# A graph network's front on one core: setup and input blocks as two stages, or merged into one

## The chip, the cores and the metric

The kernel runs on one core of a Trainium2 chip. The metric is the device time of one execution in microseconds (us). The core's engines run side by side, each through its own program in order, and meet through semaphores: PE (TensorE, matrix products and transposes), DVE (VectorE), ACT (ScalarE), POOL (GpSimd) and SP (SyncE, which here issues DMA transfers).

## The reference, cut to what matters

6250 nodes with 256 features, 106250 edges sorted by destination. The reference applies a pre-norm residual block with an equivariant convolution over the edges and then two graph attention layers; only its first step is touched by the change:

```
h       = relu(layernorm(x))                  # x: 6250 x 256, no affine part
h0, h1  = h[:, :64], h[:, 64:] as 64 x 3      # 64 scalars and 64 vectors per node
s0, s1  = h0 @ W_sc0 * z / 8,   h1 . W_sc1 * z / 8      # the convolution's own skip
g0, g1  = h0 @ W_lin1_0 * z / 8, h1 . W_lin1_1 * z / 8  # what the edges gather
x_skip  = x + sin(pi/8) * s                   # kept for the residual
# then: gather g over the edges, weight, sum by destination, two attention layers
```

z is one number per node. The kernel stores g as `h_rows` and `x_skip` in DRAM, in rows by node, and the convolution reads both.

## The kernel before, in words

`build` (line 1864) runs five stages in order, each a block that all engines leave together: `setup_stage`, `input_stage`, `conv_stage`, and `gat_stage` twice. The change touches the first two.

`setup_stage` (lines 160 to 457) loads edge lists and weights, and derives small tables. SP issues the loads, then the stores of the finished tables and their reload in another layout. POOL writes constants (identity, selectors, counters). DVE works through one serial list of small instructions: the counts of steps per group of edges (lines 351 to 373), places of nodes (376 to 389), the step table, three times for a third of the steps each (391 to 408), edge flags (411 to 424), scaled weights and four products for the attention terms (429 to 441), and block places once the table is back (443 to 455).

`input_stage` (565 to 702) works on 26 blocks of 256 nodes, as two tiles of 128 nodes with a node per partition. Per block: SP loads x into one of four buffers (590) and, by a second load of the same rows, into one of four skip buffers (595). DVE takes mean and variance (`moments`, 539), ACT the deviation (553), DVE its reciprocal and -mean/deviation (559, 562). ACT forms relu((x - mean)/deviation) in four pieces, 64 scalars and 192 vector components for each tile, the latter read with a step of three elements and written in planes (655, 657). PE transposes (686, four), ACT copies to SBUF (665), PE multiplies by the joined weights `lin1` into PSUM (698: 256 columns of g and 256 of s for each tile). DVE scales s by z and adds it to the skip buffer, both tiles (634, 636); ACT scales g by z into `rows` (673); SP stores both (600, 602). POOL clears the accumulators for the convolution in one instruction (615).

The order is set by `in_order`: in pass t every engine does its parts at fixed lags. DVE does scales of block t, statistics of t+1, skip of t-2; PE transposes t and then the products of t-1. So DVE's skip of t-2 comes two passes after the statistics on which the transposes ahead of these products rest. The passes are a hardware loop over four blocks at a time.

Of the kernel before, what the change touches and what calls it, by code (L numbers as in the profile page):

```python
# [18 lines left out]
F32 = mybir.dt.float32  # L19
# [5 lines left out]
P = 128  # L25
# [134 lines left out]
def setup_stage(nc, m):  # L160
    io = m.io
    with ExitStack() as ctx:
        def sb(name, shape, dt=F32):
            return ctx.enter_context(nc.sbuf_tensor(name, shape, dt))

        def sem(name):
            return m.sems.enter_context(nc.semaphore(name))

        free = [0]

        def part(parts, width, dt=F32):
            a = m.scratch[0:parts, free[0]:free[0] + width]
            free[0] += width
            assert free[0] <= SCRATCH
            return a if dt == F32 else a.bitcast(dt)

        ends = part(1, 2 * NG, I32)
# [4 lines left out]
        widest = part(1, NG)  # L182
        wide = part(1, NG)
        span = part(1, NG, I32)
        span7 = part(1, NG, I32)
        span5 = part(1, NG, I32)
        wins = part(1, NG)
        ones_row = part(1, NG)
        incl = part(1, NG)
# [5 lines left out]
        hit = part(VP, QV * NG)  # L195
        step = part(VP, QV * 7)
        step_i = part(VP, QV * 3, I32)
# [11 lines left out]
        att = part(P, 4 * D)  # L209
        att_w = part(P, 2 * D)  # L210
        ps_rows = ctx.enter_context(nc.psum_tensor("ps_rows", [P, 512], F32))
        ps_first = ctx.enter_context(nc.psum_tensor("ps_first", [P, 512], F32))

        s_ends = sem("su_ends")
        s_edges = sem("su_edges")
        s_dstrows = sem("su_dstrows")
        s_w = sem("su_weights")
        s_zero = sem("su_zeroed")
        s_pool = sem("su_pool")
        s_dve = sem("su_dve")  # L220
        s_first = sem("su_first_broadcast")
        s_bc = sem("su_rows_broadcast")
        s_tab = sem("su_table_stored")
        s_tabback = sem("su_table_loaded")
        s_flags = sem("su_flags_stored")

        loads = [0]
        block = ctx.enter_context(nc.Block())

        @block.sync  # L230
        def _(sp):
            sp.dma_start(ends, io["dst_ends"]).then_inc(s_ends, 16)
            sp.dma_start(first_i, io["dst_t"][0:1, :]).then_inc(s_ends, 16)
            sp.dma_start(last_i, io["dst_t"][P - 1:P, :]).then_inc(s_ends, 16)
            rows_at = [io["dst_line"][k * GE:(NG + k) * GE].rearrange("(g j) -> g j", j=GE) for k in range(2)]
            sp.dma_start(line[:, 0:GE], rows_at[0]).then_inc(s_dstrows, 16)
            sp.dma_start(line[:, GE:GE + 2], rows_at[1][:, 0:2]).then_inc(s_dstrows, 16)
            sp.dma_start(m.src[:, :], io["src_t"]).then_inc(s_edges, 16)
            sp.dma_start(m.dst[:, :], io["dst_t"]).then_inc(s_edges, 16)
            sp.dma_start(m.sh[:, :], io["sh_t"]).then_inc(s_edges, 16)  # L240

            sp.wait_ge(s_zero, 1)
            todo = [(m.nvec[:, 0:NT], io["nvec_t"])]
            todo += [(m.fc0[0:NBAS, 0:RN], io["fc_w0"]), (m.fc0[NBAS:2 * NBAS, RN:2 * RN], io["fc_w0"])]
            todo += [(m.fc1[0:RN, :], io["fc_w1"]), (m.fc1[RN:2 * RN, :], io["fc_w1"])]
            for c in range(2):
                for half in range(2):
                    rows = slice(half * MUL, half * MUL + MUL)
                    at = half * MUL
                    scalar_part = c == 0 and half == 0  # L250
                    todo.append((m.lin1[rows, c, at:at + MUL], io["W_lin1_0" if scalar_part else "W_lin1_1"]))
                    todo.append((m.lin1[rows, c, 2 * MUL + at:2 * MUL + at + MUL],
                                 io["W_sc0" if scalar_part else "W_sc1"]))
            lo, hi = slice(0, MUL), slice(MUL, 2 * MUL)
            todo += [(m.lin2[lo, 0, :], io["W_lin2_0"][hi, :]), (m.lin2[hi, 0, :], io["W_lin2_0"][lo, :]),
                     (m.lin2[:, 1, :], io["W_lin2_1"])]
            for l in range(2):
                todo.append((m.wz[l][:, :, 0:D], io[f"W{l}"].rearrange("(c p) n -> p c n", p=P)))
                todo.append((m.bias[l][:, :], io[f"b{l}_t"]))
                todo.append((att[:, (2 * l) * D:(2 * l + 1) * D], io[f"al{l}"].partition_broadcast(P)))  # L260
                todo.append((att[:, (2 * l + 1) * D:(2 * l + 2) * D], io[f"ar{l}"].partition_broadcast(P)))
            for dst, src in todo:
                sp.dma_start(dst, src).then_inc(s_w, 16)
            loads[0] = len(todo)

            sp.wait_ge(s_dve, TABLE_DONE)
            for q in range(QV):
                at = slice(q * VP, (q + 1) * VP)
                for k in range(3):
                    sp.dma_start(m.steps_i[k:k + 1, at].rearrange("o v -> v o"),  # L270
                                 step_i[:, 3 * q + k:3 * q + k + 1]).then_inc(s_tab, 16)
                sp.dma_start(m.steps_f[0:1, at].rearrange("o v -> v o"),
                             step[:, 7 * q + 6:7 * q + 7]).then_inc(s_tab, 16)
            sp.wait_ge(s_tab, 4 * QV * 16)
            sp.dma_start(m.tab[:, 0:VT], m.steps_i[0:1, :]).then_inc(s_tabback, 16)
            sp.dma_start(m.tab[:, VT + 1:2 * VT + 1], m.steps_i[1:2, :]).then_inc(s_tabback, 16)
            sp.dma_start(m.tab[:, 2 * VT + 1:3 * VT + 1], m.steps_i[2:3, :]).then_inc(s_tabback, 16)
            sp.dma_start(m.minus_base[:, :], m.steps_f[0, :].partition_broadcast(P)).then_inc(s_tabback, 16)

            sp.wait_ge(s_dve, FLAGS_DONE)  # L280
            by_head = m.tile_flags.rearrange("(g h e) j -> h g (e j)", h=HEADS, e=G + 1)
            for h in range(HEADS):
                sp.dma_start(by_head[h], flags).then_inc(s_flags, 16)
            sp.dma_start(m.run_flags, runs).then_inc(s_flags, 16)
            sp.wait_ge(s_tabback, 64)
            sp.wait_ge(s_flags, 16 * (HEADS + 1))
            sp.wait_ge(s_edges, 48)

        @block.gpsimd
        def _(pool):  # L290
            nc.gpsimd.memset(m.ident[:], 0.0)
            nc.gpsimd.memset(m.perm[:], 0.0)
            nc.gpsimd.memset(m.lane_sel[:], 0.0)
            nc.gpsimd.memset(m.headsel[:], 0.0).then_inc(s_pool, 1)
            pool.wait_ge(s_pool, 1)
            nc.gpsimd.affine_select(out=m.ident[:], in_=m.ident[:], compare_op=ALU.not_equal, fill=1.0, base=0,
                                    pattern=[[-1, P]], channel_multiplier=1)

            sel = m.headsel[:, :, :].rearrange("h c (a f) -> h (c a) f", a=2)
            nc.gpsimd.affine_select(out=sel, in_=sel, compare_op=ALU.not_equal, fill=1.0, base=0,  # L300
                                    pattern=[[-1, HEADS], [0, HF]], channel_multiplier=1)
            fwd, bwd = [m.perm[:, k * LANES:(k + 1) * LANES].rearrange("r (h e) -> r h e", h=HEADS) for k in range(2)]

# [18 lines left out]
        def _(pe):  # L322
            pe.wait_ge(s_dve, FIRST_DONE)
            nc.tensor.matmul(ps_first[:, 0:NB * NG], ones_lhs, first_f, start=True, stop=True).then_inc(s_first, 1)
            pe.wait_ge(s_dve, ROWS_DONE)
            nc.tensor.matmul(ps_rows[:, 0:3 * NG], ones_lhs, rows3, start=True, stop=True).then_inc(s_bc, 1)

        marks = {}

        @block.vector  # L330
        def _(dve):
# [1587 lines left out]
```

## Time and profile before

| | us |
|---|---|
| median of three runs | 3570.48 (3568.5 to 3572.27) |
| profiled execution | 3570.17, of which the span is 3568.1 |
| setup stage, start of the span to its last block barrier | about 0 to 44 |
| input stage, to DVE's first instruction of the convolution | about 44 to 145.6 |
| convolution | about 146 to 1240 |
| two attention layers | about 1240 to 3568 |

A timeline row has start, duration, engine, line, operation, output and inputs, and in brackets the idle time before it with what ended that. A row of stretches gives for each engine its busy time in the stretch and the number of instructions, then TensorE's granted clock (1.00 is 2.4 GHz, 0.50 is 1.2 GHz), the DMA engines' busy share and GB/s.

### The profile page before, as it was taken

How to read it: one execution, taken by the hardware profiler on the slowest of the kernel's cores; microseconds unless marked ns; L12 is line 12 of the kernel's file. 1: busy time of each engine (PE TensorE's matmuls, PEld its weight loads, DVE VectorE, ACT ScalarE, POOL GpSimd, SP SyncE). 2: the span in 40 equal slices, each digit the busy share in tenths (PEclk: the TensorE clock that was granted, in tenths of full speed). 3: DMA queues.
4: the chain of work that ended last, by engine and by line, in shares of the span. 5: the costliest groups of instructions: out<-in, count | busy, mean ns of one | idle time of the engine just before them, and what ended most of it. 6: DMA issues, size and time to landing. Idle time of an engine off the chain costs nothing. (4 is left out here: it accounts for less than half of the span.)

```text
span 3568.1 us, 105041 instructions
## 1 busy us (share of the span) xinstructions
PE 2937.6 (82%) x33900; PEld 2192.7 (61%) x33901; DVE 2373.6 (67%) x7260; ACT 1317.0 (37%) x4738; POOL 2540.4 (71%) x2519
## 2 busy tenths in 40 slices
PE   3688888888888759989898989875888888888886
PEld 2455555555555547767677767664666666666665
DVE  6587778777778736666666666654666666666665
ACT  4633333333333224444444444432333333333332
POOL 3277777777777647777777777746777777777773
PEclk9899998988899855555555555555555555555555
DMA  6644444444444334444444444433444444444442
GB/s 199 219 132 131 127 133 128 127 131 125 127 130 129 116 90 124 124 129 124 123 124 125 124 123 130 125 86 108 123 123 121 121 121 122 126 127 122 121 122 83
DMA packets 259185, 450.20 MB, mean 126 GB/s; under 512 B 83953, under 2 KB 162357, under 8 KB 259007
## 3 DMA queue, kind: packets, MB, share of 16 engines
q0 software_dynamic: 119808, 334.13, 33.3%
q1 hardware_dynamic: 139327, 115.47, 10.5%
q8 instruction: 23, 0.38, 0.0%
q14 instruction: 27, 0.22, 0.0%
HBM read 389.29 MB, written 60.10 MB: 126 GB/s over the span
## 5 line engine op out<-in xcount | busy, mean ns | idle before, releaser
L1465 POOL DMA_INDIRECT nodes<-z_rows,scratch x1664 | 1675.5, 1007 | 612.8 <-issue 484.9
L961 POOL DMA_INDIRECT scratch<-h_rows,scratch x832 | 833.2, 1001 | 328.7 <-issue 308.5
L1542 PE MATMUL ge_part<-nodes,scratch 128*32 128x64 f32 x13312 | 446.1, 312 | 31.6 <-DVE scratch L1725 28.1
L1437 ACT COPY scratch<-ge_part 128x260 f32<-128x260 f32 x208 | 78.3, 376 | 963.2 <-PE ge_part L1547 963.2
L1542 PEld LDWEIGHTS ge_part<-nodes,scratch 128*32 128x32 f32 x13312 | 347.2, 166 | 69.6 <-DVE scratch L1725 41.8
L1099 DVE TENSOR_TENSOR nodes<-ce_w,scratch 128x768 f32<-128x768 f32 x416 | 377.1, 948 | 0.0
L1432 ACT ACTIVATE scratch<-scratch 128x32 f32<-128x32 f32 x1664 | 375.3, 309 | 0.1
L1005 PE MATMUL ce_part<-nodes,scratch 128*32 128x128 f32 (+1 forms) x6656 | 311.5, 335 | 76.3 <-DVE nodes L1099 75.9
L985 PE MATMUL ce_w<-fc_sb,scratch 64*128 64x256 f32 x1664 | 273.1, 453 | 97.9 <-ACT scratch L892 97.9
L1725 DVE TENSOR_TENSOR scratch<-scratch 128x256 f32<-128x256 f32 x624 | 241.9, 415 | 144.9 <-ACT ge_fac L1423 104.1
L1005 PEld LDWEIGHTS ce_part<-nodes,scratch 128*32 128x32 f32 x6656 | 200.2, 121 | 184.4 <-DVE nodes L1099 94.2
L985 PEld LDWEIGHTS ce_w<-fc_sb,scratch 64*128 64x128 f32 x1664 | 166.3, 214 | 226.0 <-issue 196.8
L1556 PE MATMUL ge_sum<-scratch 128*128 128x128 f32 x832 | 250.5, 455 | 0.0
L1678 DVE TENSOR_TENSOR scratch<-nodes,ge_er 128x32 f32<-128x32 f32 x208 | 38.8, 186 | 300.8 <-DMA nodes<-z_rows,scratch 300.6
L1487 PE MATMUL ge_hotT<-scratch 128*128 128x4 f32 x416 | 119.7, 358 | 142.0 <-DVE scratch L744 141.9
L1527 PEld LDWEIGHTS ge_sum<-ge_fac,lane_sel 36*128 36x128 f32 x832 | 189.3, 314 | 65.1 <-issue 57.7
L924 ACT COPY nodes<-ce_part 128x512 f32<-128x512 f32 x104 | 61.0, 586 | 429.2 <-PE ce_part L1005 429.2
L1494 PE MATMUL ge_er<-scratch 128*128 128x16 f32 x832 | 213.7, 377 | 1.1 <-ACT scratch L1396 1.1
L1097 DVE TENSOR_TENSOR nodes<-ce_w,scratch 128x512 f32<-128x512 f32 x208 | 143.3, 689 | 105.8 <-DMA scratch<-h_rows,scratch 91.1
L1527 PE MATMUL ge_sum<-ge_fac,lane_sel 36*128 36x1 f32 x832 | 206.9, 350 | 0.0
L1487 PEld LDWEIGHTS ge_hotT<-scratch 128*128 128x128 f32 x416 | 106.4, 316 | 157.3 <-issue 110.2
L1688 DVE TENSOR_TENSOR_SCAN scratch<-scratch,ge_eT 36x128 f32<-36x128 f32 x208 | 98.1, 472 | 151.3 <-PE ge_eT L1500 151.3
(217 smaller groups left out, 5513.1 us busy)
## 6 DMA issues: line engine op xcount, KB each, us to landing
nodes<-z_rows,scratch POOLq DMA_INDIRECT x1664
nodes<-hT SPq DMA_DIRECT2D x56, 256.0 KB
scratch<-x SPq DMA_DIRECT2D x52, 256.0 KB, 3.6
scratch<-h_rows,scratch POOLq DMA_INDIRECT x832
z_rows<-scratch SPq DMA_DIRECT2D x28, 264.0 KB
z_rows<-nodes SPq DMA_DIRECT2D x28, 264.0 KB
nodes<-x_skip SPq DMA_DIRECT2D x28, 256.0 KB, 2.9
x_rows<-nodes SPq DMA_DIRECT2D x28, 256.0 KB
```

The costliest lines, as they stand in the source:

```text
L961: nc.gpsimd.indirect_dma_start(xg[u][:, i * D:(i + 1) * D], None, m.h_rows, bass.IndirectOffsetOnAxis(ap=idx[r][:, k:k + 1], axis=0)).then ...
L985: ins = nc.tensor.matmul(ps_w[q][:, 2 * half + a, :, :].rearrange("p k f -> p (k f)"), hidT[u][rows, col:col + P], m.fc1[rows, :], start=T ...
L1005: ins = nc.tensor.matmul(here, hots[u][:, at:at + TW], these, start=(q == 0 and c == 0), stop=(q == 1), skip_group_check=True)
L1099: ins = V.tensor_tensor(out[:, :, 1 + 3 * k:4 + 3 * k, :], w[:, :, 2 + k:3 + k, :].broadcast_to([P, UNIT, 3, MUL]), x[:, :, 1:4, :], ALU.mult)
L1432: ins = nc.scalar.activation(weighted(k, h), one_hot(r, k), ACT.Copy, scale=ex[u][:, h * (G + 1) + k:h * (G + 1) + k + 1])
L1465: nc.gpsimd.indirect_dma_start(zg[r][:, k * ZW:(k + 1) * ZW], None, m.z_rows[layer], bass.IndirectOffsetOnAxis(ap=idx[r][:, k:k + 1], axis ...
L1487: nc.tensor.matmul(ps_er4, selT, erw[r], start=True, stop=True).then_inc(er4_ps, 1)
L1494: ins = nc.tensor.matmul(ps_er[:, q * W:(q + 1) * W], hotT[:, q * P:(q + 1) * P], er4, start=(q == 0), stop=True, skip_group_check=True)
L1527: nc.tensor.matmul(ps_sum[u][:, FAC + c:FAC + c + 1], m.lane_sel[:, c * P:(c + 1) * P], fac[u][:, :], start=(c == 0), stop=True, skip_grou ...
L1542: ins = nc.tensor.matmul(ps_part[j * TW:(j + 1) * TW, h * HF:(h + 1) * HF], weighted(k, h), zg[r][:, k * ZW + h * HF:k * ZW + (h + 1) * HF ...
L1556: nc.tensor.matmul(ps_sum[u][:, c * NW:(c + 1) * NW], sums[:, c * P:(c + 1) * P], pick[u], start=False, stop=True, skip_group_check=True)
L1725: return V.tensor_tensor(out, one.broadcast_to([P, NB // 2, HEADS, TW]), by.broadcast_to([P, NB // 2, HEADS, TW]), ALU.mult)
```

## The change

One stage, `front_stage`, takes the place of both. The list of setup work is cut up and placed between the blocks' parts in every engine's program. The 26 blocks are written out, without a hardware loop. A partition holds two neighbouring nodes (2 KB in one piece), so z is brought into that order by PE once. x is loaded once into one of eight buffers, and the skip is added in place there. The mean is subtracted and the ReLU taken by POOL, without the division; 1/deviation goes into the factors z that scale the outputs (`rz`). DVE adds the skip of tile 0 only; for tile 1 ACT scales s out of PSUM into `tmp`, and POOL adds it. POOL clears the accumulators in 26 pieces. The attention terms come from PE transposes and small products, no longer from DVE. The step table is made for all three thirds at once. Later stages are as before.

```diff
-        setup_stage(nc, m)
-        input_stage(nc, m)
+        front_stage(nc, m)
 
+        # SP
+            load(0)
+            load(1)
+            sp.dma_start(m.nvec[:, 0:NT], io["nvec_t"]).then_inc(s_nvec, 16)
+            # then three small loads, load(2), 8 loads of lin1, load(3) to load(7)
+            for n in range(NPB):
+                between(n)              # a piece of the setup's loads and stores
+                store(n)                # waits rows, skip and skip_add of block n
+                if X_SLOTS <= n + 6 < NPB:
+                    load(n + 6)
 
+        # POOL
+            def hidden(n):
+                u = n % 2
+                x, h = tile(b.x[n % X_SLOTS]), tile(b.h[u])
+                pool.wait_ge(s_mv, n + 1)
+                if n >= 2:
+                    pool.wait_ge(s_pT, n - 1)
+                for t in range(2):
+                    mean = b.mv[u][:, 2 * t:2 * t + 1]
+                    nc.gpsimd.tensor_scalar(h[:, t, 0:MUL], x[:, t, 0:MUL], mean, 0.0, ALU.subtract, ALU.max)
+                    ins = nc.gpsimd.tensor_scalar(h[:, t, MUL:D].rearrange("p (c v) -> p c v", c=3),
+                                                  x[:, t, MUL:D].rearrange("p (v c) -> p c v", c=3), mean, 0.0, ALU.subtract, ALU.max)
+                ins.then_inc(s_h, 1)
+            def skip_add(n):
+                u = n % 2
+                sk = tile(b.x[n % X_SLOTS])[:, 1, :]
+                pool.wait_ge(s_tmp, n + 1)
+                nc.gpsimd.tensor_tensor(sk[:, 0:MUL], b.tmp[u][:, 0:MUL], sk[:, 0:MUL], ALU.add)
+                vectors = sk[:, MUL:D].rearrange("p (v c) -> p v c", c=3)
+                nc.gpsimd.tensor_tensor(vectors, b.tmp[u][:, MUL:D].rearrange("p (c v) -> p v c", c=3), vectors,
+                                        ALU.add).then_inc(s_skip_pool, 1)
+            for n in range(NPB + 2):
+                if n < NPB:
+                    hidden(n)
+                if n >= 2:
+                    skip_add(n - 2)
+                ...
+                if n < NPB:
+                    zero(n)             # memset of 128 x 1024
 
+        # PE
+            pair_scales()               # z into pair order, after nvec has landed
+            for n in range(NPB + 1):
+                if n < NPB:
+                    transposes(n)       # waits hidden(n)
+                if n >= 1:
+                    products(n - 1)     # tile 0, then tile 1, a signal after each
+                ...
 
+        # DVE
+            def skip(n, t):
+                dve.wait_ge(s_pO, 2 * n + t + 1)
+                dve.wait_ge(s_rz, n + 1)
+                ...
+            for n in range(NPB + 2):
+                if n == 1:
+                    pair_scales()
+                    step_counts()
+                if n >= 2:
+                    skip(n - 2, 0)
+                if n < NPB:
+                    statistics(n)
+                if 1 <= n <= NPB:
+                    scales(n - 1)
+                if n == 2:
+                    node_places()
+                elif n == 3:
+                    table()
+                elif n == 4:
+                    edge_flags()
+                elif n == 8:
+                    lane_places()
+                    second_weights()
+                elif n == 16:
+                    block_places()
 
+        # ACT
+            def skip_terms(n):
+                act.wait_ge(s_pO, 2 * n + 2)
+                if n >= 2:
+                    act.wait_ge(s_skip_pool, n - 1)
+                nc.scalar.activation(b.tmp[n % 2], pO[n % 2][1][:, D:2 * D], ACT.Copy,
+                                     scale=b.rz[n % 4][:, 3:4]).then_inc(s_tmp, 1)
+            for n in range(NPB + 2):
+                if n < NPB:
+                    deviation(n)
+                    copy_hT(n)
+                if 1 <= n <= NPB:
+                    act.wait_ge(s_rz, n)
+                    skip_terms(n - 1)
+                    rows(n - 1, 0)      # waits skip(n - 1, 0)
+                    rows(n - 1, 1)      # waits skip_terms(n - 1)
+                ...
```

## Rows read from the trace of the kernel before

**Rows 1.** Stretches, the setup stage and the input stage: busy time by engine.

```profile
0.00:44.00 44.00, 3.15 (x4) 1.00 (x5) 28.39 (x111) 0.02 (x1) 3.83 (x22) 1.00 0.51 149
44.00:146.00 102.00, 68.31 (x312) 50.54 (x312) 60.36 (x262) 81.53 (x209) 27.84 (x1) 0.99 0.84 268
```

**Rows 2.** Timeline, SP's issues of one block, and DMA issues of x, input stage.

```profile
103.50 0.40 SPq L600 DMA_DIRECT2D h_rows<-scratch  x1
scratch<-x SPq DMA_DIRECT2D x52, 256.0 KB, 3.6
```

**Rows 3.** Timeline of DVE and PE in two blocks at the full clock.

```profile
101.22 0.28 DVE L634 SCALAR_TENSOR_TENSOR scratch<-in_pO,nvec,scratch 128x64 f32<-128x64 f32 x1 [0.44 <-PE in_pO L698]
101.74 0.28 DVE L634 SCALAR_TENSOR_TENSOR scratch<-in_pO,nvec,scratch 128x64 f32<-128x64 f32 x1
102.26 0.66 PE L686 MATMUL in_pT<-ident,scratch 128*128 128x128 f32 x4 [1.21 <-ACT scratch L657]
102.62 0.75 DVE L542 BATCH_NORM_STATS2 scratch<-scratch 128x6 f32<-128x256 f32 x2
102.79 1.99 PE L698 MATMUL in_pO<-lin_sb,scratch 128*128 128x256 f32 x8
103.52 0.25 DVE L546 BATCH_NORM_AGGREGATE scratch<-scratch 128x2 f32<-128x6 f32 x2 [0.15 <-DVE scratch L542]
105.08 0.28 DVE L634 SCALAR_TENSOR_TENSOR scratch<-in_pO,nvec,scratch 128x64 f32<-128x64 f32 x1 [1.31 <-PE in_pO L698]
```

**Rows 4.** Groups by line and shape, ACT in the input stage.

```profile
L657 ACT ACTIVATE scratch<-scratch 128x192 f32<-128x192 f32 x52 | 37.0, 711 | 0.0
L655 ACT ACTIVATE scratch<-scratch 128x64 f32<-128x64 f32 x52 | 21.9, 421 | 0.9 <-DVE scratch L562 0.9
L673 ACT ACTIVATE scratch<-in_pO,nvec 128x256 f32<-128x256 f32 x52 | 21.8, 472 | 11.7 <-DVE scratch L636 11.7
```

**Rows 5.** Timeline of POOL up to the input stage.

```profile
0.24 0.10 POOL L1913 MEMSET const-float32-0.0<- 128x1 f32 x1 [0.24 <-issue]
1.77 0.28 POOL L296 TENSOR_SCALAR_AFFINE_SELECT ident<-ident 128x128 f32<-128x128 f32 x1 [0.25 <-POOL headsel L294]
2.02 0.41 POOL L300 TENSOR_SCALAR_AFFINE_SELECT headsel<-headsel 4x256 f32<-4x256 f32 x1
44.06 27.84 POOL L615 MEMSET nodes<- 128x33280 f32 x1 [39.46 <-POOLq L162]
```

**Rows 6.** Timeline of the input stage's first products, PE and DVE.

```profile
53.25 1.12 PE L686 MATMUL in_pT<-ident,scratch 128*128 128x128 f32 x4 [1.22 <-ACT scratch L657]
54.16 3.62 PE L698 MATMUL in_pO<-lin_sb,scratch 128*128 128x256 f32 x8
57.82 0.28 DVE L634 SCALAR_TENSOR_TENSOR scratch<-in_pO,nvec,scratch 128x64 f32<-128x64 f32 x1 [3.12 <-PE in_pO L698]
```

**Rows 7.** Stretches around changes of the granted clock, all engines.

```profile
58.00:140.00 82.00, 62.44 (x295) 45.90 (x294) 55.16 (x238) 72.46 (x188) 13.90 (x1) 1.00 0.91 291
171.00:205.00 34.00, 29.24 (x348) 19.26 (x348) 27.90 (x50) 12.11 (x32) 25.95 (x27) 1.00 0.45 137
205.00:212.00 7.00, 6.11 (x49) 4.38 (x50) 4.87 (x7) 1.58 (x6) 5.17 (x7) 0.51 0.38 112
```

**Rows 8.** Timeline, start of the stage: first load of x, DVE's step counts.

```profile
3.14 0.66 DVE L351 CAST scratch<-scratch 1x416 f32<-1x416 int32 x1
8.83 0.16 DVE L373 TENSOR_SCALAR nsteps<-scratch 1x2 int32<-1x2 int32 x1
44.44 1.94 SPq L590 DMA_DIRECT2D scratch<-x  x4
47.07 0.75 DVE L542 BATCH_NORM_STATS2 scratch<-scratch 128x6 f32<-128x256 f32 x2 [7.61 <-DMA scratch<-x]
```

**Rows 9.** Timeline, end of the input stage.

```profile
140.21 0.84 ACT L673 ACTIVATE scratch<-in_pO,nvec 128x256 f32<-128x256 f32 x2 [0.89 <-DVE scratch L636]
145.59 0.06 DVE L1190 MEMSET scratch<- 128x1 f32 x1 [5.42 <-PEq L568]
```

More of the change, by code:

```diff
@@ L181, in setup_stage @@
         spans = part(1, NB * NG)
[L182 to L189, printed above, removed]
+        widest, wide, wins, ones_row, incl = [part(1, NG) for _ in range(5)]
+        span, span7, span5 = [part(1, NG, I32) for _ in range(3)]
         rows3 = part(1, 3 * NG)
@@ L208, in setup_stage @@
         done_by = part(1, QT + 1)
[L209 to L227, printed above, removed]
+        att_col = part(P, 8)
+        head_of = part(P, 2 * HEADS)
+        att_sel = part(P, 8 * HEADS)
+        ps_rows, ps_first = ps("rows"), ps("first")
+        pT = [ps(f"pT{u}") for u in range(2)]
+        pO = [[ps(f"pO{u}{t}") for t in range(2)] for u in range(2)]
+        x_in = [sem(f"x_in{r}") for r in range(X_SLOTS)]
+        st_skip = [sem(f"st_skip{r}") for r in range(X_SLOTS)]
+        st_rows = [sem(f"st_rows{r}") for r in range(ROW_SLOTS)]
+        (s_bn, s_mv, s_sd, s_rs, s_rz, s_h, s_pT, s_hT, s_pO, s_rows, s_skip, s_tmp, s_skip_pool) = [
+            sem(n) for n in ("bn", "mv", "sd", "rs", "rz", "h", "pT", "hT", "pO", "rows", "skip", "tmp", "skip_pool")]
+        (s_ends, s_edges, s_dstrows, s_lin1, s_nvec, s_w, s_zero, s_blank, s_ident, s_iota, s_lanes, s_heads, s_sel, s_dve, s_pairs,
+         s_first, s_bc, s_tab, s_tabback, s_flags, s_attT, s_att_wT, s_att, s_att_out) = [
+            sem(n) for n in ("ends", "edges", "dstrows", "lin1", "nvec", "weights", "zeroed", "blank", "ident", "iota", "lanes",
+                             "heads", "sel", "dve", "pairs", "first", "rows_broadcast", "table_stored", "table_loaded",
+                             "flags_stored", "attT", "att_wT", "att", "att_out")]
+        WEIGHTS = 2 + 2 + 3 + 6 + 6
+        marks = {}
         block = ctx.enter_context(nc.Block())
@@ L240, in _ @@
[L240 to L253, printed above, removed]
@@ L321, in _, with pair_scales @@
         @block.tensor
         def _(pe):
[L323 to L328, printed above, removed]
+            def pair_scales():
+                pe.wait_ge(s_ident, 1)
+                pe.wait_ge(s_nvec, 16)
+                for t in range(2):
+                    for half in range(2):
+                        ins = nc.tensor.matmul(ps_rows[half * MUL:half * MUL + MUL, t * NPB:(t + 1) * NPB],
+                                               m.ident[:, t::2], m.nvec[:, half:NT:2], start=True, stop=True,
+                                               skip_group_check=True)
+                ins.then_inc(s_pairs, 1)
@@ new lines, in transposes, with products @@
+            def transposes(n):
+                h = tile(b.h[n % 2])
+                pe.wait_ge(s_h, n + 1)
+                for c in range(2):
+                    for t in range(2):
+                        ins = nc.tensor.transpose(pT[n % 2][:, c * PB + t * P:c * PB + (t + 1) * P],
+                                                  h[:, t, c * P:(c + 1) * P], m.ident[:])
+                ins.then_inc(s_pT, 1)
+            def products(n):
+                u = n % 2
+                if n == 0:
+                    pe.wait_ge(s_lin1, 8 * 16)
+                pe.wait_ge(s_hT, n + 1)
+                for t in range(2):
+                    if n >= 2:
+                        pe.wait_ge(s_rows, 2 * (n - 2) + t + 1)
+                    for c in range(2):
+                        out = pO[u][t][:, :].rearrange("p (k f) -> p k f", k=2)[:, :, c * P:(c + 1) * P]
+                        ins = nc.tensor.matmul(out, b.hT[u][:, c * PB + t * P:c * PB + (t + 1) * P],
+                                               m.lin1[:, c, :], start=(c == 0), stop=True, skip_group_check=True)
+                    ins.then_inc(s_pO, 1)
@@ L338, in done, with statistics @@
                 dve.wait_ge(s_dve, count[0])
-            V = nc.vector
-            V.memset(m.fc0[:], 0.0)
-            V.memset(m.lin1[:], 0.0).then_inc(s_zero, 1)
+            def statistics(n):
+                u = n % 2
+                dve.wait_ge(x_in[n % X_SLOTS], 16 * (n // X_SLOTS + 1))
+                x = tile(b.x[n % X_SLOTS])
+                for t in range(2):
+                    ins = V.bn_stats(b.stat[u][:, 6 * t:6 * t + 6], x[:, t, :])
+                ins.then_inc(s_bn, 1)
+                dve.wait_ge(s_bn, n + 1)
+                for t in range(2):
+                    ins = V.bn_aggr(b.mv[u][:, 2 * t:2 * t + 2], b.stat[u][:, 6 * t:6 * t + 6])
+                ins.then_inc(s_mv, 1)
@@ L343, in _ @@
+            V.memset(m.lin1[:], 0.0)
+            V.memset(m.fc0[:], 0.0).then_inc(s_zero, 1)
             V.memset(m.eps[:], EPS)
-            V.memset(runs, LOW)
-            V.memset(flags, 0.0)
             V.memset(m.tab[:, VT:VT + 1], SPARE)
```

725 lines of the change are left out of this document (380 added, 345 removed).

## The prediction, on record before the result

> **What bounds the kernel now.** I read the stretches by stage first. The setup stage takes 44 us, in which DVE is busy for 28.4 us and PE for 3.2; the input stage takes 102 us, with ACT busy for 81.5, PE for 68.3, DVE for 60.4 and DMA at 0.84 [rows 1]. The change touches only these two; the convolution begins at 145.59 us [rows 9], and I take all behind that as unchanged. So the sum is the time at which the convolution begins after the change, against 145.6, added to the profiled execution's own 3570.17 us (span 3568.1), which lies 0.3 us under the median of the runs.
>
> In the input stage no engine and no queue is full. What sets its 3.9 us for a block (102 / 26, and 101.22 to 105.08 from skip to skip in [rows 3]) is a chain: the groups show ACT's four ReLU pieces, (0.42 + 0.71) x 2 = 2.26 us for a block as durations [rows 4], PE then waits for them (1.21 us idle before its transposes), and DVE waits 1.31 us for the products [rows 3]. The chain spreads over two passes, so two blocks share it.
>
> **What the change takes away.** The setup's 44 us no longer stand ahead of the blocks. The second load of x goes, 26 x 256 KB = 6.8 MB. The stage then moves 26 x 3 x 256 KB = 20.4 MB and the setup's 149 GB/s x 44 us = 6.6 MB [rows 1]; at the 291 GB/s of the stretch where DMA was 0.91 busy [rows 7] that is 93 us, which sets the end only if the blocks run faster than that. ACT's 2.26 us go to POOL. All that looks like a gain of some 50 us.
>
> **What it puts on the path.** I wrote out the order of every engine's program, and there a ring closes in one pass. DVE's pass n is skip(n-2), statistics(n), scales(n-1). PE does transposes(n-1) before products(n-2), in order. So skip(n-2), the first thing DVE does in pass n, needs products(n-2), which stand behind transposes(n-1), which need POOL's hidden(n-1), which needs statistics(n-1), the work of the pass just before. Nothing of the next block can start until that has gone round; before the change the same way had two passes. Behind the waiting skip stand DVE's statistics, and for these wait POOL, PE, ACT and SP's stores. Its pieces, from start to start where the rows allow:
>
> - skip of one tile on DVE: 101.74 - 101.22 = 0.52 us [rows 3].
> - statistics: 103.52 - 102.62 = 0.90, and 0.25 for the aggregate: 1.15 us [rows 3].
> - from the signal to POOL's start: 0.25 us, as POOL waited for its own semaphore [rows 5].
> - hidden on POOL, H: not in the trace. Four instructions over 64, 192, 64 and 192 elements. From below: the memset's 27.84 us / 33280 = 0.84 ns an element, x 512 = 0.43, and four times the 0.10 us of a memset of one column: 0.83 us. From above: ACT's 2.26 us for the same pieces [rows 4]. The nearest rows are POOL's own selects that read and write: 0.28 us for 128 elements, 0.41 for 256, so 1.0 ns an element over 0.155 fixed: 0.22 and 0.35, twice: 1.13 us [rows 5]. They read without a step; the 192 here are read with a step of three, which on ACT made 192 elements dearer (0.71) than 256 (0.47) [rows 4]. I take 1.3.
> - POOL to PE and transposes to products: 0.05, an estimate, and 102.79 - 102.26 = 0.53 us [rows 3].
> - tile 0's products: the eight records take 1.99 us and DVE starts 105.08 - 102.79 = 2.29 after their start; with half the records 2.29 - 1.0 = 1.3 us [rows 3].
>
> That is 0.52 + 1.15 + 0.25 + 1.3 + 0.05 + 0.53 + 1.3 = 5.10 us for a block at the full clock.
>
> The Trainium skill, GPSIMD Engine Reference, section "Performance pitfalls for Q7 kernels", states that a read whose step exceeds 8 bytes costs GpSimd some 2.9 cycles an element instead of some 1.9; the step here is 12 bytes. By its figures and the page's 1.2 GHz hidden would be 2 x (64 x 1.9 + 192 x 2.9) / 1.2 = 1.13 us before any cost per instruction; with 0.10 for each of four it is 1.53, and the forecast would be 5.5 us later. No run here shows it yet.
>
> **The clock.** At the stage's first products the rows show the lower level: transposes to products 54.16 - 53.25 = 0.91 us, eight records in 3.62, the next DVE work 57.82 - 54.16 = 3.66 after their start, so 1.85 with half of them [rows 6]. From 58 to 140 us PE is busy for 62.4 of 82 us and the granted clock is 1.00 (2.4 GHz) [rows 7]. In the convolution it fell to 0.51 at 205 us after a stretch in which PE was busy for 29.2 of 34 us [rows 7], so a PE that looks busy is no safety. In the ring PE works 0.66 + 1.99 = 2.65 of 5.10 us and then rests for 2.4, longer than any rest in [rows 3]. At 1.2 GHz the ring is 0.52 + 1.15 + 0.25 + 1.3 + 0.05 + 0.91 + 1.85 = 6.03 us. The trace does not say which; I take a third of the blocks at the lower level, 5.41 us, and the two ends as none and all.
>
> **What is hidden, and by what.** DVE rests for 3.0 us in a ring (5.10 less 0.52, 1.15 and 0.4 of scales). Into that go the setup pieces behind step_counts, out of 28.4 us in all [rows 1] from which the four attention products leave for PE. All fit but the table, which is one list in one pass: I allow 1.5 us. POOL's other work, a clearing of 1024 columns (0.84 ns x 1024 = 0.86 us) and skip_add of 256 elements (0.4 to 1.0 us), fits into its 3.8 us of rest. SP issues three transfers a block at 0.40 us [rows 2], beside some 44 of setup in 26 passes; loads run six blocks ahead. ACT has 0.47 x 3 [rows 4] and the copies it had. If POOL's cover went, hidden itself would start late: that needs 3.8 us of other work, over twice what it has.
>
> **Sum.** Start: nvec is SP's third issue, at about 1.6 us; with the 2.6 us from issue to first use that x showed (44.44 to 47.07) [rows 8] it is there at 4.3; bringing z into order 0.9; step_counts 8.99 - 3.14 = 5.85 us [rows 8], on the path here since they stand ahead of statistics(1); these 1.15: 12.2 us. Then 24 rings to statistics(25): 24 x 5.41 = 129.8. Table 1.5. Tail: 0.25 + 1.3 + 0.05 + 0.53, products of block 24 and 25 at 1.99 each, 0.3 to the reader, tmp 0.47 and rows 0.84: 7.7. From the end of the last rows to the convolution 145.59 - 141.05 = 4.5 [rows 9]. Together 155.7, which is 10.1 us later than 145.6: 3580 us. A difference of 0.2% (7.1 us) is about what a measurement can tell from none.
>
> **The rivals.**
>
> - The ring at the full clock throughout: 24 x 5.10 = 122.4, begin at 148.3: 3573 us, no change. For it: 82 us at 1.00 in this stage [rows 7]; against it: PE's longer rests.
> - The ring at 1.2 GHz throughout: 24 x 6.03 = 144.7, and 3.6 us more in the tail: begin at 174, 3599 us; with H at 2.26 too, 24 x 6.99, 3622 us. For it: the first products at 1.2 GHz [rows 6], and a fall in the convolution without a rest [rows 7]; against it: 82 us of this stage at 1.00. The Trainium skill, TensorE: Matmul & The Clock Gate, section "The HAM clock gate", states that the throttled state is the default and activity releases it, which speaks for this rival. The trace agrees at the stage's start, where PE had done nothing [rows 6].
> - POOL is cheap and the change pays: H = 0.83 at the full clock, ring 4.63, 24 x 4.63 = 111.1, table 2.0, tail 7.2: begin at 137.0, 3562 us, faster. It decides where H is under 0.9 us at the full clock. For it: the memset's rate [rows 5]; against: the step of three.
> - The stage is set by DMA, as the smaller traffic suggests: 93 us and some 8 at the ends, about 3525 us. The order above rules it out unless a wait is not what it seems.
>
> **How the numbers follow.** Forecast 0.40, full clock 0.27, low clock or dear POOL 0.14, cheap POOL 0.16, DMA 0.03. The forecast alone reaches from 3574 to 3588. Range 3558 to 3604: it leaves out DMA, the lower part of cheap POOL and the upper half of low clock, some 0.16. Faster by over 0.2%: most of cheap POOL and DMA, 0.19. Within 0.2%: the full clock and the lower edge of the forecast, 0.34. Slower: 0.47.
>
> **What would show it.** Right: DVE's longest wait is its skip for PE's products, some 2.5 us in each block; statistics start every 5 to 6 us; POOL's two pieces a tile sum to 1.1 to 1.6 us a block; DMA is under 0.6 in the stage; the convolution starts near 156 us. Wrong: statistics at 4 us or less, or DVE waiting for x, or POOL's skip_add holding hidden back, or a convolution that runs differently from before.

## The result, and the profile after

The kernel after takes 3634.11 us (median of 8 runs, 3629.65 to 3637.83), the kernel before 3570.59 us (8 runs, 3565.48 to 3572.27): a ratio of 1.0178, 95% interval 1.0167 to 1.0189. The forecast was 3580 us with a range to 3604. The direction was right; the time lies 30 us above the range. The profiled execution took 3637.81 us, 3636.0 of them span.

Nearly all of it stands ahead of the convolution. VectorE (DVE) enters that at 205.11 us, where it was 145.59 [rows 9]: 59.5 us later. In the medians the difference is 63.5 us. From DVE's entry to the end the thirteen profiles of merged kernels, after and the twelve experiments below, have 3423 to 3438 us, 3429 in the mean, and the one of before has 3422.5. The prediction took this part as unchanged; whether some 4 to 7 us arise there stays open, as one profile of before can't settle it.

The merged stage as one stretch (columns as in [rows 1]):

```profile
0.00:207.00 207.00, 111.40 (x348) 82.46 (x349) 66.06 (x287) 55.22 (x142) 132.66 (x213) 0.71 0.38 129
```

No engine is full: GpSimd (POOL) has 133 of 207 us, TensorE (PE) 111, DVE 66, ScalarE (ACT) 55, and DMA is at 0.38 where the input stage had 0.84 [rows 1]. This is the picture of a chain of waits. The view of waits names it (12 to 207 us: engine and line, what it waited for, us in total, times, longest):

```profile
DVE nodes L598 <- PE fr_pO L542: 121.8, 24, 5.7
PE fr_pT L527 <- POOL nodes L444: 80.3, 25, 6.9
ACT nodes L768 <- PE fr_pT L527: 68.6, 25, 4.4
POOL nodes L443 <- DVE scratch L580: 62.1, 25, 4.1
```

DVE's skip waits for the products, PE's transposes for POOL's ReLU, POOL's ReLU for DVE's statistics: three engines, each waiting for the next, 24 or 25 times in 26 blocks. One round in the timeline, at PE's lower clock (1.2 GHz):

```profile
121.99 0.28 DVE L598 SCALAR_TENSOR_TENSOR nodes<-fr_pO,scratch,nodes 128x64 f32<-128x64 f32 x1 [5.75 <-PE fr_pO L542]
122.51 0.74 DVE L576 BATCH_NORM_STATS2 scratch<-nodes 128x6 f32<-128x256 f32 x2
123.64 0.59 POOL L443 TENSOR_SCALAR nodes<-nodes,scratch 128x64 f32<-128x64 f32 x1 [2.75 <-DVE scratch L580]
124.19 1.02 POOL L444 TENSOR_SCALAR nodes<-nodes,scratch 128x192 f32<-128x192 f32 x1
...
126.80 1.11 PE L527 MATMUL fr_pT<-ident,nodes 128*128 128x128 f32 x4 [3.46 <-POOL nodes L444]
127.71 3.62 PE L542 MATMUL fr_pO<-lin_sb,nodes 128*128 128x256 f32 x8
...
129.73 0.28 DVE L598 SCALAR_TENSOR_TENSOR nodes<-fr_pO,scratch,nodes 128x64 f32<-128x64 f32 x1 [3.78 <-PE fr_pO L542]
```

From skip to skip: 0.52 to the statistics, 1.13 to POOL, 3.16 to PE, 0.91 to the products, 2.02 to the next skip, 7.74 us in all. A round at the lower clock with no setup work beside it takes 7.54, with 3.02 from POOL to PE:

```profile
78.87 0.74 DVE L576 BATCH_NORM_STATS2 scratch<-nodes 128x6 f32<-128x256 f32 x2
80.00 0.52 POOL L443 TENSOR_SCALAR nodes<-nodes,scratch 128x64 f32<-128x64 f32 x1 [1.72 <-DVE scratch L580]
83.02 1.12 PE L527 MATMUL fr_pT<-ident,nodes 128*128 128x128 f32 x4 [3.01 <-POOL nodes L444]
...
86.41 0.74 DVE L576 BATCH_NORM_STATS2 scratch<-nodes 128x6 f32<-128x256 f32 x2
```

That is the ring of the prediction, piece for piece, with one piece of quite another size: POOL's, 3.0 us where 1.35 were taken. The groups (0 to 200 us) show why:

```profile
L444 POOL TENSOR_SCALAR nodes<-nodes,scratch 128x192 f32<-128x192 f32 x52 | 53.4, 1027 | 0.0
L443 POOL TENSOR_SCALAR nodes<-nodes,scratch 128x64 f32<-128x64 f32 x52 | 28.1, 540 | 63.5 <-DVE scratch L580 63.5
L432 POOL MEMSET nodes<- 128x1024 f32 x26 | 24.7, 949 | 0.1
L455 POOL TENSOR_TENSOR nodes<-scratch,nodes 128x192 f32<-128x192 f32 x26 | 17.7, 679 | 0.0
```

ReLU takes POOL 2 x (1.03 + 0.54) = 3.1 us for a block, as durations. ACT took 2.26 [rows 4].

### The profile page after: what moved, and what is told of

It reads as the page before. It is cut to its first block and busy times, and to the rows that moved or that the text cites. A ratio compares the mean times of both kernels' runs of the same rounds, so it can differ in the third digit from the quotient of the medians.

```text
span 3636.0 us, 104838 instructions
## 1 busy us (share of the span) xinstructions
PE 2980.6 (82%) x33932; PEld 2225.5 (61%) x33933; DVE 2348.7 (65%) x7172; ACT 1288.7 (35%) x4664; POOL 2648.7 (73%) x2708
```

## The experiments

The theory is the ring, with 3.1 us of POOL in it; the rivals are that POOL is full, that PE's clock is the cause, or that the engine given the work is simply too slow for it. A table first; "entry" is DVE's first instruction of the convolution in the profiled run (before 145.6, after 205.1). Ratios are to the kernel before on the same chip.

| run | entry, us | median, us | ratio, 95% interval |
|---|---|---|---|
| e1_skip_last | 147.4 | 3580.69 | 1.0013 [1.0003, 1.0022] |
| e2_relu_act | 194.5 | 3620.24 | 1.0121 [1.0104, 1.0138] |
| e3_skip_last_relu_act | 203.5 | 3629.26 | 1.0159 [1.0142, 1.0176] |
| e4_skip_last_relu_split | 188.1 | 3620.06 | 1.0132 [1.0114, 1.0149] |
| e5_pe_filler | 190.6 | 3624.96 | 1.0137 [1.0120, 1.0154] |
| e6_forms | 197.6 | 3637.74, one run | |
| e7_skip_dve | 247.1 | 3677.29, one run | |
| e8_best | 177.9 | 3612.51 | 1.0115 [1.0098, 1.0132] |
| e9_products_first | 145.9 | 3579.11 | 1.0011 [1.0001, 1.0021] |
| e10_skip_both_last | 137.2 | 3565.34 | 0.9969 [0.9958, 0.9980] |
| e12_split_products_first | 118.1 | 3548.93 | 0.9924 [0.9908, 0.9941] |
| e13_split_rows_late | 125.1 | 3552.02 | 0.9931 [0.9914, 0.9947] |

**The wait moved on DVE.** The same work, in another order (with four buffers for mean and variance instead of two):

```diff
             for n in range(NPB + 2):
                 ...
-                if n >= 2:
-                    skip(n - 2, 0)
                 if n < NPB:
                     statistics(n)
                 ...
+                if n >= 2:
+                    skip(n - 2, 0)
```

> The merged stage with one move: DVE does skip(n-2) as the last thing of its pass, behind statistics(n) and scales(n-1), with four buffers for mean and variance. Ring theory: statistics(n) no longer wait for the products of n-2, so two blocks share the way round, 7.4 / 2 = 3.7 us, and POOL's own work sets the block, 3.06 + 1.0 + 0.95 = 5.0 us instead of 7.4: the convolution begins near 148 us instead of 205, total 3575 to 3585. Rival, POOL is simply full: it has the same work, so the stage stays at 7.4 us a block, total 3634. Rival, PE's clock is what costs: no change either, 3634, unless the clock rises.

Entry at 147.4, 57.7 us earlier, as the ring theory had it. In the view of waits (12 to 200 us) DVE's wait for the products falls from 121.8 to a quarter:

```profile
PE fr_pT L527 <- POOL nodes L444: 44.4, 23, 6.9
DVE nodes L598 <- PE fr_pO L542: 31.7, 20, 3.0
```

POOL now works nearly without rest: it is busy for 106.9 of the 110 us from 20 to 130. Its ReLU, skip addition and clearing are 3.1 + 1.0 + 0.95 = 5.1 us for a block as durations, and 4.74 from start to start (100.75 to 105.49), as its pieces overlap a little. So opening the ring gains 58 us, and POOL's load still leaves the merged stage no faster than the two before.

**The wait moved on PE.** The same ring opened at another place, again with all work kept:

```diff
             for n in range(NPB + 1):
-                if n < NPB:
-                    transposes(n)
                 if n >= 1:
                     products(n - 1)
+                if n < NPB:
+                    transposes(n)
```

> The kernel after with one thing changed: TensorE's pass runs the products of the block before first and the transposes of this block second. Every instruction and every piece of work is kept. Ring theory: the products that VectorE's skip waits for no longer stand behind transposes that wait for ReLU, so the ring closes over two passes and not one; GpSimd, with 5.1 us a block, is then the bound, as in the run with the skip last. The convolution begins between 145 and 153 us, total 3576 to 3588. Rival, that the stage is slow because GpSimd and VectorE take too long for what they have (whatever the order on TensorE): unchanged, 205 us and 3634 us.

Entry at 145.9, at the edge of what the ring theory gave and far from the rival's 205. Two edits on two engines, neither of which takes any work away, end at the same time within 1.5 us: that is the ring shown. Behind both stands the same bound: in this run too POOL is busy for 84.5 of the 88 us from 12 to 100, where it had 61.3 in after (columns as in [rows 1]):

```profile
12.00:100.00 88.00, 60.17 (x230) 42.16 (x229) 48.88 (x189) 32.53 (x88) 84.54 (x134) 0.83 0.61 195
```

**The ring made longer, POOL made emptier.** Both tiles' skips on DVE at the head of its pass; ACT's scaling and POOL's addition go.

```diff
                 if n >= 2:
                     skip(n - 2, 0)
+                    skip(n - 2, 1)
-                    skip_add(n - 2)      # POOL
-                    skip_terms(n - 1)    # ACT
```

> The kernel after, with the second tile's skip done on VectorE as the first's, right behind it at the head of the pass; ScalarE's scaling and GpSimd's addition of that tile are gone. Ring theory: GpSimd loses 1.0 us a block that is not on the ring, and the ring gains the wait for the second tile's products (1.0 to 1.8 us more, by the clock) and 0.52 us of skip: 36 to 60 us later, the convolution at 240 to 265 us, total 3670 to 3697. Rival, that GpSimd is simply full: it loses 1.0 us a block, the stage gets 20 to 26 us shorter, the convolution at 179 to 185, total 3608 to 3615.

POOL loses 1.0 us a block and the entry comes 42 us later, at 247.1. In the timeline the ring is 9.24 us at the lower clock (101.41 to 110.65). A full POOL is thereby excluded as the cause of after's time.

**The clock.** Three products of no use, behind the real ones, fill PE's rest:

```diff
                     products(n - 1)
+                    for _ in range(3):
+                        nc.tensor.matmul(pT[(n + 1) % 2][:, 0:2 * P], b.hT[(n - 1) % 2][:, 0:P], m.lin1[:, 0, :], ...)
```

> The merged stage with three more matrix products of 256 columns behind each block's own, into the transposes' PSUM bank of the next block, which overwrites them; nothing reads them. They fall into PE's rest of some 3 us and should hold the granted clock at 1.00. Ring theory: transposes and tile 0's products then take 0.9 us less in the blocks that ran at 1.2 GHz, about two thirds of them, so 13 to 18 us in all, total 3615 to 3622. Rival, the clock is what costs: the stage falls back to near the kernel before, total 3580 or less. Rival, POOL is full: no change, 3634.

The stretch from 70 to 110 us of after and of this run (last columns: granted clock, DMA share, GB/s), then one round of this run's ring:

```profile
70.00:110.00 40.00, 23.93 (x76) 16.98 (x75) 10.36 (x48) 11.83 (x30) 27.15 (x41) 0.70 0.45 157
```

```profile
70.00:110.00 40.00, 26.35 (x120) 21.78 (x120) 10.37 (x48) 12.60 (x32) 28.90 (x44) 0.91 0.53 181
...
100.31 0.28 DVE L602 SCALAR_TENSOR_TENSOR nodes<-fr_pO,scratch,nodes 128x64 f32<-128x64 f32 x1 [4.44 <-PE fr_pO L542]
101.96 0.52 POOL L443 TENSOR_SCALAR nodes<-nodes,scratch 128x64 f32<-128x64 f32 x1 [1.45 <-DVE scratch L584]
104.99 0.65 PE L527 MATMUL fr_pT<-ident,nodes 128*128 128x128 f32 x4 [2.12 <-POOL nodes L444]
105.48 1.89 PE L542 MATMUL fr_pO<-lin_sb,nodes 128*128 128x256 f32 x8
106.55 0.28 DVE L602 SCALAR_TENSOR_TENSOR nodes<-fr_pO,scratch,nodes 128x64 f32<-128x64 f32 x1 [4.44 <-PE fr_pO L542]
```

The clock rises from 0.70 to 0.91 in this stretch (from 70 to 190 us it rises from 0.67 to 0.89), the ring at the full level (2.4 GHz) is 6.24 us, and the entry comes 14.5 us earlier, inside what was expected of it; the median ended 3 us above its range. The expected 1.00 was not reached: ten of this run's 24 rounds still take 7.4 us or more, against fifteen in after. So the clock is worth at least a quarter of the loss. It follows from the ring: PE waits in it, and with the wait filled by other work the granted clock was higher.

**What POOL's ReLU is paid for.** One block in four each: as it is; vectors without the step of three; one instruction over all 256 columns; a constant in place of the mean. Three blocks in four thus leave out a part of the computation.

> The merged stage with POOL's ReLU in four forms, block by block in turn: as it is; the 192 read and written in a row, so that the vector components are not brought into planes; one piece of 256 in a row; and zero in the instruction for the mean read from memory. The last three leave out part of the computation. If the step of three is what makes POOL dear, the 192 fall from 1.0 us to about 0.6 and the piece of 256 takes about 0.7. If it is a cost per instruction, the piece of 256 takes about 0.8 for 0.5 + 1.0 and the pieces in a row stay near what they are. If it is the mean read from memory, the last form alone is cheaper.

POOL's timeline, in this order (one tile each, the third form both tiles):

```profile
66.90 0.49 POOL L452 TENSOR_SCALAR nodes<-nodes,scratch 128x64 f32<-128x64 f32 x1
67.37 1.01 POOL L453 TENSOR_SCALAR nodes<-nodes,scratch 128x192 f32<-128x192 f32 x1
...
74.35 0.49 POOL L444 TENSOR_SCALAR nodes<-nodes,scratch 128x64 f32<-128x64 f32 x1
74.82 0.92 POOL L445 TENSOR_SCALAR nodes<-nodes,scratch 128x192 f32<-128x192 f32 x1
...
80.31 2.28 POOL L448 TENSOR_SCALAR nodes<-nodes,scratch 128x256 f32<-128x256 f32 x2 [2.75 <-DVE scratch L589]
...
87.17 0.42 POOL L452 TENSOR_SCALAR nodes<-nodes 128x64 f32<-128x64 f32 x1
87.56 0.94 POOL L453 TENSOR_SCALAR nodes<-nodes 128x192 f32<-128x192 f32 x1
```

Without the step, 64 elements take 0.49 and 192 take 0.92 us: 3.4 ns an element over some 0.27 fixed. The step of three adds 0.09, the mean as an operand 0.07. The price is the element itself, over three times the 1.0 ns that I had read off POOL's selects [rows 5]. The Trainium skill, GPSIMD Engine Reference, section "Performance pitfalls for Q7 kernels", states half as much again for a read of over 8 bytes' step; here, at 12 bytes, the step made it a tenth (0.92 to 1.01), and the measurement decides. By these rows the cheaper forms save 0.18, 0.72 and 0.28 us a block. From statistics to statistics at the lower clock, the rounds with the four forms take 7.54, 7.36, 6.84 and 7.21 us: ReLU's time goes into the round nearly one to one, as a piece of a ring does. Averaged over the four forms the rows give 0.3 us a block, some 7.7 us in 26 blocks, and the entry came 7.5 us earlier. The whole time of this single run, 3637.74 us, shows no such gain: behind the entry it took 3438 us, the longest of all profiles.

**ReLU on ACT.** ACT did it in 2.26 us a block [rows 4], so moving it back should gain, with the ring left (first run) and with the skip last (second run, the two edits together); the third gives tile 0 to ACT and leaves tile 1 with POOL.

```diff
+            def hidden_act(n):                   # ACT; DVE gives the negated mean nm
+                act.wait_ge(s_nm, n + 1)
+                for t in (0, 1):                 # (0,) in the third run
+                    nc.scalar.activation(h[:, t, 0:MUL], x[:, t, 0:MUL], ACT.Relu, bias=nm)
+                    ...
                 if n < NPB:
                     deviation(n)
+                    hidden_act(n)
                     copy_hT(n)
```

> The merged stage with its ReLU back on ACT, four pieces as in the kernel before, with the mean negated by DVE for it; the order of DVE and PE as in the changed kernel. Ring theory: the ring loses POOL's 3.06 us and its 0.1 of wake-up and gains ACT's 1.65 from start to start, 0.2 for the last piece's end and 0.3 for the negation: about 1.0 us a block less, 24 us in all, total 3605 to 3615. Rival, POOL is full: its work falls from 5.0 to 1.95 us a block and the stage falls to what the next engine allows, under 4 us a block, total under 3560. Rival, the clock: no change, 3634.

> Both edits together: tile 0's skip at the end of VectorE's pass (no ring), and ReLU on ScalarE instead of GpSimd (four activations a block with the negated mean). Ring theory: with the ring gone the busiest engine sets the pace, and that is no longer GpSimd (5.1 us a block with the skip last) but ScalarE: 2.1 us of its own pieces (rows 0.42 + 0.47, tmp 0.42, deviation and evictions) and 1.65 us of ReLU, 3.8 us a block, with some waits about 4.1 to 4.5. The convolution begins between 122 and 133 us, total 3555 to 3567, under the kernel before. Rival, that the ring still closes by another way (VectorE's statistics behind ScalarE's evictions, ScalarE's ReLU behind the statistics): 5 us or more a block, the convolution at 147 or later, total 3580 or more.

> Tile 0's skip at the end of VectorE's pass, and ReLU of tile 0 on ScalarE, of tile 1 on GpSimd. Ring theory: GpSimd has 1.55 us of ReLU, 1.0 us of skip addition and 0.95 us of clearing a block, 3.5 us in all, ScalarE 2.9 us; the pace is that of the fuller one with its waits, 3.6 to 4.3 us a block. The convolution begins between 110 and 128 us, total 3543 to 3561, at or under the run with the ReLU on ScalarE alone. Rival, that what is left is a chain of latencies through all engines and not the fullest engine: the same 5 us a block as with the skip last alone, the convolution at 142 to 148, total 3575 to 3582.

All three missed: entries at 194.5, 203.5 and 188.1 instead of 181, 122 to 133 and 110 to 128. The second run's rival on record, a ring that still closes (147 us or later), was borne out, though by another way than it named. The skip last, worth 58 us alone, is worth nothing here: with it the entry is 9 us later than without. These 9 us arise early: behind the setup work in its pass the skip comes late, and ACT's evictions wait 2.9 and 5.8 us for it, which they don't in the first run. The second run's timeline shows a round of 6.83 us that has no part of DVE in it:

```profile
103.92 0.47 ACT L782 ACTIVATE scratch<-fr_pO,scratch 128x256 f32<-128x256 f32 x1 [2.28 <-PE fr_pO L527]
104.29 0.83 ACT L775 ACTIVATE scratch<-fr_pO,scratch 128x256 f32<-128x256 f32 x2
105.01 0.30 ACT L750 ACTIVATE scratch<-scratch,eps 128x2 f32<-128x2 f32 x1
105.19 0.35 ACT L757 ACTIVATE nodes<-nodes,scratch 128x64 f32<-128x64 f32 x1
...
106.73 1.11 PE L512 MATMUL fr_pT<-ident,nodes 128*128 128x128 f32 x4 [2.89 <-ACT nodes L758]
107.64 3.03 PE L527 MATMUL fr_pO<-lin_sb,nodes 128*128 128x256 f32 x8
...
110.75 0.47 ACT L782 ACTIVATE scratch<-fr_pO,scratch 128x256 f32<-128x256 f32 x1 [2.28 <-PE fr_pO L527]
```

ACT's ReLU of block n+1 stands behind its scaling and eviction of n-1 (L782, L775). These wait for the products of n-1, which stand on PE behind the transposes of n, which wait for ACT's ReLU of n. I had opened one ring and closed another, through ACT. The first run has the same period within 0.01 us (its scaling starts at 88.02 and 94.85), and its ReLU starts (89.29) right behind ACT's evictions and deviation, 0.67 us after the negated mean is there, so there too ACT's ring sets the pace.

**Both skips last on DVE, and ReLU split.** The run that was to beat both kernels is the third of these, with the second skip on DVE at the end of the pass as well:

```diff
                 if n >= 2:
                     skip(n - 2, 0)       # DVE, end of the pass
+                    skip(n - 2, 1)
-                    skip_add(n - 2)      # POOL
-                    skip_terms(n - 1)    # ACT
```

> Both tiles' skips on VectorE at the end of its pass, ReLU of tile 0 on ScalarE and of tile 1 on GpSimd; x still loaded once. Ring theory: no ring; a block costs VectorE 0.99 us of statistics and 1.05 us of skip with its small pieces, GpSimd 1.55 + 0.95 us, ScalarE about 2.5 us, TensorE 1.7 us at full clock and 3.4 at half; so 3.3 to 4.2 us a block, set by TensorE at half clock or by the transfers. The convolution begins between 105 and 125 us, total 3538 to 3558: faster than the kernel before by 0.4 to 1 percent. Rival, that a chain of latencies and not a full engine is left: about 5 us a block, total 3575 to 3582, no faster.

Entry at 177.9, 3612.51 us: over the theory's range and the rival's both. ACT's ring is in it too, and now goes through DVE, as ACT's evictions wait for DVE's skips (view of waits, 12 to 200 us):

```profile
DVE nodes L590 <- PE fr_pO L531: 67.9, 46, 3.0
PE fr_pT L516 <- ACT nodes L763: 59.2, 24, 7.2
ACT scratch L780 <- DVE nodes L591: 48.9, 33, 9.3
```

Three runs then open that ring, or do without it.

```diff
 # e12: TensorE                          # e13: ScalarE
+    if n >= 1: products(n - 1)         -    if 1 <= n <= NPB: rows(n - 1, 0), rows(n - 1, 1)
     if n < NPB: transposes(n)          +    if n >= 2:        rows(n - 2, 0), rows(n - 2, 1)
-    if n >= 1: products(n - 1)
```

> The run with the ReLU split and both skips last, with TensorE's products ahead of its transposes. In that run the trace shows a ring of one pass through ScalarE: its ReLU of block n, the transposes behind it, the products of n-1 in order behind these, VectorE's skips, ScalarE's evictions of n-1, which stand ahead of its ReLU of n+1; 6.35 us. Theory of that ring: with the products first it is gone; what is left in one pass is the chain copy, products, transposes, copy: 0.6 + 3.0 + 1.1 = 4.7 us at half clock, 2.9 at full, and VectorE's and ScalarE's work of 3 us. 3.5 to 4.8 us a block, the convolution between 108 and 141 us, total 3540 to 3575. Rival, that ScalarE's ReLU is slow for its work or its waits on VectorE's negated mean: unchanged, 6.35 us a block, about 178 us and 3612 us.

> The run with the ReLU split and both skips last, with ScalarE's evictions put off by one pass (it evicts block n-2 where it evicted n-1); TensorE's order is as in the kernel after. Theory of the ring through ScalarE: its ReLU no longer stands behind an eviction that waits for products of the pass just before, so it closes over two passes: 3.3 to 4.3 us a block, the convolution between 105 and 128 us, total 3538 to 3562, the fastest of all. Rival, that the order on TensorE is what matters and not ScalarE's: unchanged, about 178 us and 3612 us.

The same kernel with one order changed on PE, or one on ACT, comes 59.8 and 52.8 us earlier to the convolution by the profiles (e8_best's profiled execution, 3604.59 us, is 8 us under its median); both ended where the theory of ACT's ring had them, and not where their rivals did. That the second would be the fastest of all was not borne out: the first enters 7 us earlier, and the intervals of the two ratios overlap. The first runs its blocks at 3.1 us in undisturbed rounds and 3.5 in the mean from 58 to 104 us, under the 3.9 of before, with x loaded once and the setup hidden (58 to 110 us, DMA 0.88, granted clock 0.97):

```profile
58.00:110.00 52.00, 41.17 (x209) 32.23 (x207) 41.01 (x173) 35.50 (x95) 34.86 (x45) 0.97 0.88 313
...
118.10 0.06 DVE L1300 MEMSET scratch<- 128x1 f32 x1 [5.04 <-PEq L185]
```

3548.93 us is 0.76% under the kernel before and, by the two ratios (0.9924 / 1.0178), 2.5% under the kernel after. The last run keeps ReLU on POOL and puts both skips last on DVE:

```diff
             for n in range(NPB + 2):     # DVE
-                if n >= 2:
-                    skip(n - 2, 0)
                 ...
+                if n >= 2:
+                    skip(n - 2, 0)
+                    skip(n - 2, 1)
-                    skip_add(n - 2)      # POOL
-                    skip_terms(n - 1)    # ACT
```

> ReLU stays on GpSimd (3.1 us a block), both tiles' skips on VectorE at the end of its pass; ScalarE's scaling and GpSimd's addition are gone. Ring theory: GpSimd has 3.1 + 0.95 = 4.1 us a block; the ring over two passes (statistics 1.0, hidden 3.1, transposes and products 2.6 to 4.7, skips 1.0) is 7.8 to 10 us, so 3.9 to 5 us a block by the clock. The convolution begins between 119 and 143 us, total 3552 to 3577: at or under the kernel before. Rival, that a wait of another engine for the products (ScalarE's evictions, ahead of its deviation) closes a ring of one pass again: 6 us or more, the convolution past 165, total above 3598.

Entry at 137.2 and 3565.34 us, within its range, and the merge pays by 0.3%. From 60 to 125 us POOL is busy for 61.7 of 65 us, so there its load is the bound (4.1 us a block as durations, 3.84 from statistics to statistics in the last rounds); ahead of that, rounds with setup work take up to 12.3 us.

## Why the prediction was wrong

Its reading of the order was right, and its number was not. Point by point:

- **The ring**: right. DVE's longest wait is its skip for PE's products, as said, though 5 us in a block and not 2.5; opened on DVE, on PE or made longer, it moved the end as a ring does. DMA's share is 0.38, under the 0.6 given. The rivals of full DMA and of cheap POOL fell.
- **Hidden on POOL, H**: the step that failed. 1.3 us were taken, between 0.83 and 2.26; it took 3.03 us in e5_pe_filler's round up to the transposes. The low end came from a memset, the value from selects, and the upper end from another engine's price for the same pieces [rows 4, 5]; the upper end, the one that mattered, was no bound for POOL. The 1.53 us worked out beside it fell short by half as well. The sum 1.1 to 1.6 named as the mark of a right step showed it wrong at first sight.
- **The other pieces** at the full clock: 3.75 us taken with the 0.05 to PE set beside H, 3.21 measured (6.24 less 3.03). The wake to POOL is some 0.1 and not 0.25; tile 0's products are 1.07 and not 1.3. By luck these errors hid some 13 us of what H was short.
- **The clock**: half right. That PE's rests in the ring lower it was foreseen; a third of the blocks at the lower level, and 0.93 us each for it, were too little. A plain round is 7.54 there, 1.30 us more than at full clock. The mean of the 24 rounds, (188.97 - 11.69) / 24 = 7.39 us between statistics(1) and statistics(25), is 1.15 over the full-clock round; 0.07 of that is the edge flags' (next point), and the 1.08 left are 83% of 1.30. Fillers in e5_pe_filler took 14.5 us of these 26 away. Statistics were to start every 5 to 6 us. That PE "had done nothing" ahead of the stage's first products was loose: it had worked 3.15 us in the setup [rows 1] and then rested for 41; and the granted clock is recorded as 1.00 there, so only the products' own times [rows 6] speak for the lower level.
- **What is hidden**: the table fits, and its 1.5 us were hardly needed (7.81 us for its round). The edge flags, taken as hidden, cost 1.7: their round takes 9.26, as POOL's ReLU took 4.7 us up to PE beside them (35.69 to 40.39) instead of 3.0. DVE's rest hid the work, but POOL, on the ring, was slower beside it.
- **Start and end**: start 12.2, measured 11.69. From statistics(25) to the entry 12.2 were taken (7.7 and 4.5), 16.1 measured.

The sum, against the forecast of 5.41 us a round: H adds 3.03 - 1.35 = 1.68, the other pieces take 0.54, the clock adds 1.08 - 0.31 = 0.77 and the edge flags 0.07; 1.98 us, in 24 rounds 47.5, of which H is 40. With -0.5 at the start, -1.5 for the table and 3.9 at the end the entry moves from 155.7 to 205.1. The rival "ring at 1.2 GHz with H at 2.26", 3622 us, came nearest, and lay in the tail that the range left out.

## What to carry to other kernels

When work moves from one engine to another, write out every engine's order and follow each wait back through what stands ahead in order: if the way returns to its start within one pass, the engines take turns, and no engine's load tells the time. Such a ring opens by reordering alone (a late skip, 58 us; products ahead of transposes, 59 and 60 us; late evictions, 53 us), and moving work to open it can close another, as ReLU on ACT did. A price for an operation that the trace lacks must have a bound from the engine that will run it; where there is none, the range has to reach as far as a multiple of the nearest row.

## What the runs showed that was not expected

- POOL's two-operation TENSOR_SCALAR on f32 costs 3.4 ns an element and some 0.27 us fixed on 128 partitions, a memset 0.93 ns (949 ns for 1024), ACT's ReLU of 192 elements 0.71 us [rows 4] against POOL's 1.03.
- Small DVE instructions took longer beside POOL's work, and POOL's beside DVE's. In after, beside POOL's memset at 7.75 us, two of DVE's over 1x104 took 1.19 and 1.11 us, which took 0.20 and 0.19 in before; beside the edge flags (a DVE TENSOR_TENSOR of 104x1024 and what follows it), POOL's 64 elements took 1.57 us instead of 0.54 and its 192 took 1.63 instead of 1.03:

```profile
7.56 1.19 DVE L620 TENSOR_SCALAR scratch<-scratch 1x104 int32<-1x104 int32 x1
7.69 1.11 DVE L621 TENSOR_SCALAR scratch<-scratch 1x104 int32<-1x104 int32 x1
7.75 0.94 POOL L432 MEMSET nodes<- 128x1024 f32 x1
...
35.69 1.57 POOL L443 TENSOR_SCALAR nodes<-nodes,scratch 128x64 f32<-128x64 f32 x1 [2.81 <-DVE scratch L580]
35.76 1.23 DVE L690 TENSOR_TENSOR scratch<-scratch 104x1024 f32<-104x1024 int32 x1
37.24 1.63 POOL L444 TENSOR_SCALAR nodes<-nodes,scratch 128x192 f32<-128x192 f32 x1
```

The Trainium skill, SBUF — State Buffer, section "Who interferes with whom", states that DVE and GpSimd share a pair of ports under an exclusive lock; the rows fit that, and no run here took the two apart to show it.
